# Selective-scan layer with routed experts: statistics of the second normalisation, the copy of delta times u and the carried state move off VectorE; scans lose their padded columns

**Trace summary.** One profiled execution on the slowest core, in us unless ns is written; L12 is line 12 of the kernel. 1 busy time (PEld: TensorE's weight loads), 2 busy tenths in 40 slices (PEclk: granted clock), 3 DMA queues, 4 the chain that ended last, 5 costly groups with the idle time before them and its releaser, 6 DMA issues.

```text
span 6731.5 us, 83024 instructions
## 1 busy us (share of the span) xinstructions
PE 5280.1 (78%) x27178; PEld 4287.8 (64%) x27178; DVE 4892.8 (73%) x3802; ACT 3787.8 (56%) x8026; POOL 3641.7 (54%) x1871
## 2 busy tenths in 40 slices
PE   7999966676766676666767676765299999999999
PEld 5777745555555555555555555554288888888888
DVE  6666659999999999999999999997823323322332
ACT  3444447777777777777777777774023323332332
POOL 1111138888888888888888888885211111111111
PEclk9999976677777777777777777777699999999999
DMA  2333232222222222222222222222012212221220
GB/s 96 103 100 104 96 97 62 69 68 71 69 64 73 63 74 64 75 66 72 67 69 69 69 71 63 72 66 74 7 24 73 71 31 66 73 76 21 75 72 7
DMA packets 385307, 454.72 MB, mean 68 GB/s; under 512 B 30387, under 2 KB 312115, under 8 KB 384530
## 3 DMA queue, kind: packets, MB, share of 16 engines
q1 hardware_dynamic: 364946, 414.84, 21.4%
q0 software_dynamic: 20096, 36.68, 2.9%
HBM read 332.12 MB, written 122.88 MB: 68 GB/s over the span
## 4 chain that ended last, share of the span: by engine, by line
PE 28%; POOL 24%; issue 23%; DVE 9%; POOLq 1%; ACT 0%; DVEq 0%; DMA 0%; SPq 0%; ACTq 0%
POOL buffer L598 11%; POOL buffer L613 5%; PE banks L1392 4%; PE banks L1393 4%; PE banks L1394 4%; PE banks L1374 4%; PE banks L1376 4%; PE banks L1375 4%; DVE buffer L1552 3%; DVE banks L1541 3%; POOL buffer L630 2%; POOL buffer L606 2%; POOL buffer L588 2%; POOL buffer L618 2%; PE banks L1357 1%
## 5 line engine op out<-in xcount | busy, mean ns | idle before, releaser
L598 POOL TENSOR_TENSOR buffer<-buffer 128x2048 f32<-128x2048 f32 x512 | 2136.0, 4172 | 425.6 <-ACT buffer L909 423.9
L1552 DVE TENSOR_TENSOR_SCAN buffer<-buffer,banks 128x2056 f32<-128x2056 f32 x512 | 2271.1, 4436 | 52.4 <-DVE banks L1541 10.8
L1210 PE MATMUL banks<-buffer 128*128 128x128 f32 x8192 | 1536.6, 366 | 630.9 <-POOL buffer L598 629.6
L1210 PEld LDWEIGHTS banks<-buffer 128*128 128x128 f32 x8192 | 1397.5, 195 | 789.3 <-POOL buffer L598 773.9
L917 ACT ACTIVATE buffer<-buffer 128x256 f32<-128x256 f32 x4096 | 1683.6, 494 | 0.0
L1541 DVE TENSOR_TENSOR banks<-banks,buffer 128x2048 f32<-128x2048 f32 x512 | 1174.9, 2295 | 0.0
L763 POOL DMA_INDIRECT out_dram<-buffer x80 | 130.4, 1630 | 1578.2 <-DVE buffer L1829 1207.6
L1085 ACT ACTIVATE buffer<-banks,buffer 128x256 f32<-128x256 f32 (+1 forms) x640 | 296.6, 466 | 1194.4 <-PE banks L1376 1194.4
L1374 PE MATMUL banks<-buffer 128*128 128x256 f32 (+1 forms) x2560 | 713.3, 279 | 1.5 <-DVE buffer L1788 1.5
L1376 PE MATMUL banks<-buffer 128*128 128x256 f32 (+1 forms) x2560 | 713.0, 279 | 0.0
L1375 PE MATMUL banks<-buffer 128*128 128x256 f32 (+1 forms) x2560 | 712.4, 278 | 0.0
(11 more groups left out here) (207 smaller groups left out, 9096.4 us busy)
## 6 DMA issues: line engine op xcount, KB each, us to landing
buffer<-xdbl_d SPq DMA_DIRECT2D x256, 384.0 KB, 6.8
buffer<-in_w SPq DMA_DIRECT2D x64, 1024.0 KB, 7.6
z_d<-buffer SPq DMA_DIRECT2D x32, 1024.0 KB, 5.8
u_d<-buffer SPq DMA_DIRECT2D x32, 1024.0 KB, 5.9
buffer<-u_d SPq DMA_DIRECT2D x256, 128.0 KB, 2.2
buffer<-xdbl_d SPq DMA_DIRECT2D x128, 256.0 KB, 4.8
buffer<-z_d SPq DMA_DIRECT2D x256, 128.0 KB, 2.1
buffer<-in_x SPq DMA_DIRECT2D x32, 512.0 KB, 4.7
```

The source lines that it names most:

```text
L598: pool.tensor_tensor(hv, hv, Crep[b][:, h * HN:(h + 1) * HN, :], ALU.mult)\
L1210: ins = pe.matmul(yT_ps[:, a * P:(a + 1) * P], seg(hb[(2 * c + h) % 4])[:, k, 1 + a * P:1 + (a + 1) * P], ident, start=False, stop=(h == 1 ...
L1552: dve.tensor_tensor_scan(hb[(2 * c + h) % 4], dA[h], banks[:, 0:HN * SEG], 0.0, ALU.mult, ALU.add)\
```

**Old kernel.**

| | before |
|---|---|
| median of 3 | 6734.1 us |
| profiled execution, its own time | 6733.19 us |
| profiled span | 6731.5 us |
| busy share of the span: PE / DVE / ACT / POOL | 78% / 73% / 56% / 54% |
| TensorE clock, mean granted | 0.844 |

**Reference program.**

```python
# Mamba layer: DIM 512, D_INNER 1024, D_STATE 16, L = 4096 tokens in each of 2 batches
def step(h, inp):
    u_t, d_t, b_t, c_t = inp
    dA = jnp.exp(d_t[..., None] * A)
    dBu = (d_t * u_t)[..., None] * b_t[:, None, :]
    h = dA * h + dBu
    y = jnp.einsum('bdn,bn->bd', h, c_t)
    return (h, y)
...
x = x + _L0_conv_ref(_ln_c(x), ...)        # norm, in_proj, conv, silu, scan, gate, out_proj
t = _to_tokens(x)
t = t + _L0_ffn_ref(_ln_t(t), ...)         # 8 experts, top 2, capacity 1.2, exact gelu
def _ln_t(v, eps=1e-5):
    m = jnp.mean(v, axis=-1, keepdims=True)
    s = jnp.var(v, axis=-1, keepdims=True)
    return (v - m) / jnp.sqrt(s + eps)
```

**Patch.** The change has five parts, all in stage B. (1) bn_stats and bn_aggr on VectorE go; ScalarE's copy of each token tile also sums its rows, one more ScalarE instruction makes the mean, and two Square activations with row sums give the variance. (2) The copy of delta times u to PSUM moves from VectorE to ScalarE and takes 16 more columns along. (3) Those 16 columns are the first decay times the carried state, made by a small exponential on ScalarE and a small product on GpSimd; VectorE adds them to the first column of the scan's input in one scalar_tensor_tensor, which takes the place of the copy of the carried state. (4) The scan has 8 segments of 256 columns and not of 257. (5) In the waits ahead of the scan and of its inputs the order changes, so that the semaphore of the instruction just before comes last.

```diff
-        du = [arena.take(TC) for _ in range(2)]
-        dA = [arena.take(HN * SEG) for _ in range(2)]
-        hb = [arena.take(HN * SEG) for _ in range(4)]
+        du = [arena.take(TC + NS) for _ in range(2)]
+        dA = [arena.take(HN * TC) for _ in range(2)]
+        hb = [arena.take(HN * TC) for _ in range(4)]
+        first_dA = [arena.take(NS) for _ in range(2)]
...
+        du_ps, carried_ps = bank[4][:, 0:TC], bank[4][:, TC:TC + NS]
+        du_carried_ps = bank[4][:, 0:TC + NS]
...
+        ACT_SPREAD = (13, 14)
...
# GpSimd, input_u
-                pool.tensor_tensor(du[c % 2], delta[b][:, c, :], u_t[r], ALU.mult).then_inc(sem("B_du"), 1)
+                pool.tensor_tensor(du[c % 2][:, 0:TC], delta[b][:, c, :], u_t[r], ALU.mult).then_inc(sem("B_du"), 1)
+                pool.wait_ge(sem("B_first_decays"), n + 1)
+                at_least(pool, sem("B_state_kept"), 2 * (n + 1 - NB * CI))
+                pool.tensor_tensor(du[c % 2][:, TC:TC + NS], first_dA[c % 2], state[:, b, c, :], ALU.mult)\
+                    .then_inc(sem("B_first_made"), 1)
...
# ScalarE
+            def first_decays(q, b, c):
+
+                n = NB * CI * q + CI * b + c
+                if c in (0, HC):
+                    act.wait_ge(sem("B_delta_made"), 2 * (2 * q + b) + 1 + c // HC)
+                at_least(act, sem("B_first_made"), n - 1)
+                act.activation(first_dA[c % 2], A_neg[:, c * NS:(c + 1) * NS], ACT.Exp, scale=delta[b][:, c, 0:1])\
+                    .then_inc(sem("B_first_decays"), 1)
+
+            def move_du(q, b, c):
+
+                n = NB * CI * q + CI * b + c
+                act.wait_ge(sem("B_first_made"), n + 1)
+                act.wait_ge(sem("B_du"), n + 1)
+                at_least(act, sem("B_started"), 2 * n)
+                act.activation(du_carried_ps, du[c % 2], ACT.Copy).then_inc(sem("B_du_moved"), 1)
...
-                act.activation(x1[:, a, :], out_ps, ACT.Copy).then_inc(sem("B_x1_copied"), 1)
+                act.activation(x1[:, a, :], out_ps, ACT.Copy, accum_out=x_sum[:, a:a + 1]).then_inc(sem("B_x1_copied"), 1)
+
+            def token_mean(q, b):
+
+                act.wait_ge(sem("B_x1_copied"), TT * (2 * q + b + 1))
+                act.activation(tok_mean, x_sum, ACT.Copy, scale=1.0 / DIM).then_inc(sem("B_mean"), 1)
+
+            def spread(q, b, a, scratch):
+
+                g = 2 * q + b
+                if a == 0:
+                    act.wait_ge(sem("B_mean"), g + 1)
+                act.activation(scratch, x1[:, a, :], ACT.Square, scale=-1.0, bias=tok_mean[:, a:a + 1],
+                               accum_out=sq_sum[:, a:a + 1]).then_inc(sem("B_spread"), 1)
...
                         decays(q, b, c, h)
+                        if h == 0:
+                            move_du(q, b, c)
+                        elif c < CI - 1:
+                            first_decays(q, b, c + 1)
+                        elif not last:
+                            first_decays(*after(q, b), 0)
...
# VectorE
-            def move_du(q, b, c):
-
-                n = NB * CI * q + CI * b + c
-                dve.wait_ge(sem("B_du"), n + 1)
-                at_least(dve, sem("B_started"), 2 * n)
-                dve.tensor_tensor(du_ps, one.broadcast_to([P, TC]), du[c % 2], ALU.mult)\
-                    .then_inc(sem("B_du_moved"), 1)
...
-                at_least(dve, sem("B_scanned"), m)
-                at_least(dve, sem("B_state_kept"), m + 1 - 2 * NB * CI)
-                dve.tensor_tensor(dbu[:, :, 0], one.broadcast_to([P, HN]), state[:, b, c, h * HN:(h + 1) * HN],
-                                  ALU.mult).then_inc(sem("B_carried"), 1)
                 if h == 0:
                     dve.wait_ge(sem("B_du_moved"), n + 1)
-                dve.tensor_tensor(dbu[:, :, 1:SEG],
-                                  du_ps.rearrange("p (o t) -> p o t", o=1).broadcast_to([P, HN, TC]),
-                                  Brep[b][:, h * HN:(h + 1) * HN, :], ALU.mult).then_inc(sem("B_started"), 1)
+                at_least(dve, sem("B_scanned"), m)
+                states = slice(h * HN, (h + 1) * HN)
+                dve.scalar_tensor_tensor(out=dbu[:, :, 0], in0=Brep[b][:, states, 0], scalar=du_ps[:, 0:1],
+                                         in1=carried_ps[:, states], op0=ALU.mult, op1=ALU.add)\
+                    .then_inc(sem("B_carried"), 1)
+                dve.tensor_tensor(dbu[:, :, 1:TC],
+                                  du_ps[:, 1:TC].rearrange("p (o t) -> p o t", o=1).broadcast_to([P, HN, TC - 1]),
+                                  Brep[b][:, states, 1:TC], ALU.mult).then_inc(sem("B_started"), 1)
...
                 dve.wait_ge(sem("B_carried"), m + 1)
+                dve.wait_ge(sem("B_decays"), m + 1)
                 dve.wait_ge(sem("B_started"), m + 1)
-                dve.wait_ge(sem("B_decays"), m + 1)
-
-                dve.tensor_tensor_scan(hb[(2 * c + h) % 4], dA[h], banks[:, 0:HN * SEG], 0.0, ALU.mult, ALU.add)\
+
+                dve.tensor_tensor_scan(hb[(2 * c + h) % 4], dA[h], banks[:, 0:HN * TC], 0.0, ALU.mult, ALU.add)\
                     .then_inc(sem("B_scanned"), 1)
...
-                        if not first and s in DVE_STATS:
-                            statistics(*before(q, b), DVE_STATS.index(s))
-                            if s == DVE_STATS[-1]:
-                                aggregate(*before(q, b))
```

More of the change, by code:

```diff
@@ L96, in metaformer_layer @@
     HN = NS // 2
-    SEG = TC + 1
     TT = TC // P
@@ L196, in metaformer_layer @@
         tnT = [arena.take(DIM) for _ in range(TT)]
-        bst = arena.take(TT * 6)
-        mv = arena.take(TT * 2)
+        x_sum = arena.take(TT)
+        sq_sum = arena.take(TT)
+        tok_mean = arena.take(TT)
+        variance = arena.take(TT)
         rs = arena.take(TT)
@@ L202, in metaformer_layer @@
         ln_c = [arena.take(TT) for _ in LN_CONSTANTS]
-        dbu = banks[:, 0:HN * SEG].rearrange("p (n t) -> p n t", n=HN)
-        one = banks[:, HN * SEG:HN * SEG + 1]
-        du_ps = banks[:, 5 * 512 - TC:5 * 512]
+        dbu = banks[:, 0:HN * TC].rearrange("p (n t) -> p n t", n=HN)
+        du_ps, carried_ps = bank[4][:, 0:TC], bank[4][:, TC:TC + NS]
+        du_carried_ps = bank[4][:, 0:TC + NS]
         yT_ps, y_ps = bank[5], bank[6][:, 0:TC]
@@ L235, in metaformer_layer @@
         LOG_STEPS = len(LOG_SQUARES) + 2
-        B_CONSTANTS = 6 + 2 * len(LOG_SQUARES) + 1 + len(LN_CONSTANTS)
-        DVE_STATS = (10, 12)
-        POOL_EPS = 12
+        B_CONSTANTS = 5 + 2 * len(LOG_SQUARES) + 1 + len(LN_CONSTANTS)
+        ACT_SPREAD = (13, 14)
         POOL_NEWTON = 14
@@ L596, in times_c @@
                 pool.wait_ge(sem("B_state_kept"), m + 1)
-                hv = seg(hb[(2 * c + h) % 4])[:, :, 1:SEG]
+                hv = seg(hb[(2 * c + h) % 4])
                 pool.tensor_tensor(hv, hv, Crep[b][:, h * HN:(h + 1) * HN, :], ALU.mult)\
@@ L636, in keep_logits @@
                     .then_inc(sem("B_logits_kept"), 1)
[L638 to L643, removed]
             def refine_rstd(q, b):
                 g = 2 * q + b
+                pool.wait_ge(sem("B_stats"), g + 1)
                 pool.wait_ge(sem("B_rs"), g + 1)
@@ L669, in group_b @@
                         if not first:
-                            if s == POOL_EPS:
-                                guard_variance(*before(q, b))
                             if s == POOL_NEWTON:
@@ L701, in _ @@
             keep_logits(STEPS - 1, 0, 0, y_sb[0])
-            guard_variance(STEPS - 1, 1)
             refine_rstd(STEPS - 1, 1)
@@ L908, in keep_state @@
                 act.wait_ge(sem("B_scanned"), m + 1)
-                act.activation(state[:, b, c, h * HN:(h + 1) * HN], seg(hb[(2 * c + h) % 4])[:, :, TC], ACT.Copy)\
+                act.activation(state[:, b, c, h * HN:(h + 1) * HN], seg(hb[(2 * c + h) % 4])[:, :, TC - 1], ACT.Copy)\
                     .then_inc(sem("B_state_kept"), 1)
@@ L916, in decays @@
                 for n in range(HN):
-                    ins = act.activation(seg(dA[h])[:, n, 1:SEG], delta[b][:, c, :], ACT.Exp,
+                    ins = act.activation(seg(dA[h])[:, n, 1:TC], delta[b][:, c, 1:TC], ACT.Exp,
                                          scale=A_neg[:, c * NS + h * HN + n:c * NS + h * HN + n + 1])
                 ins.then_inc(sem("B_decays"), 1)
+            def first_decays(q, b, c):
[11 more added lines that the diff above has]
+                act.activation(du_carried_ps, du[c % 2], ACT.Copy).then_inc(sem("B_du_moved"), 1)
             def skip(q, b, c):
@@ L960, in copy_x1 @@
                 act.wait_ge(sem("B_out_done"), TT * (2 * q + b) + a + 1)
-                act.activation(x1[:, a, :], out_ps, ACT.Copy).then_inc(sem("B_x1_copied"), 1)
+                act.activation(x1[:, a, :], out_ps, ACT.Copy, accum_out=x_sum[:, a:a + 1]).then_inc(sem("B_x1_copied"), 1)
[8 more added lines that the diff above has]
```

(33 more changed lines are left out.)

**After the run.** Faster: a run takes 1.2% less time than it did.

The changed kernel takes 6654.85 us (median of 4, 6654.34 to 6655.83) against 6734.12 us: a ratio of 0.9882, 95% interval 0.9865 to 0.9900, 79 us faster. The forecast was 102 us.

What follows compares the result with a forecast made beforehand. Stage B was taken as bound by VectorE (busy 978 of 1000 us); gains of 43, 48, 13 and 20 us against costs of 10, 2 and 10 us gave 102 us less, 6632 us, between 6592 and 6670 us.

Steps and rivals of the forecast that it cites:

- The copy: VectorE's copy of delta times u, stage B: worth only 0.17 us from scan to scan, in 256 tiles 43 us.
- the statistics: VectorE's statistics instructions and aggregations in stage B: 0.89 plus 0.6 us, so 1.5 us in each of 32 groups, 48 us.
- waits for ScalarE: VectorE waiting for ScalarE, which now delivers the copy in PSUM: 10 us against the gain, called the weak point.
- the end of the stage: End of stage B: some 2 us against the gain.
- Eight columns fewer: VectorE's scan and product in stage B: 0.017 and 0.009 us less, 512 times both, 13 us gained.
- The order of the waits: VectorE's idle time, about 0.16 us in each half: the order may give back 0.04 us of it, 20 us.
- The scalar_tensor_tensor: VectorE in stage B: may cost 0.02 us more than the copy it replaces, 10 us against the gain.
- The strongest case against the change: ScalarE's copy 0.5 us too late in each of 256 tiles, 128 us, time about 6760 us; slower overall given 0.04.
- GpSimd: GpSimd in stage B: gains 16 small columns' work for each tile and stays below VectorE.

**Why the prediction was right in direction and size, and which terms were off.**

The kernel went from 6734.1 to 6654.9 us, 79 us less; the forecast was 102 us less. The main cause: stage B is a chain of 512 scans on VectorE (a half is one scan with what VectorE does for its input), and the change took two kinds of instructions out of it. The distance between scans fell from 7.19 to 7.02 us in 256 halves (43 us, the copy of delta times u), and from 7.43 and 7.96 to 7.02 us in two halves of each of 31 groups (42 us, the statistics). With the statistics put back on VectorE the kernel takes 6691.4 us and not 6654.9 us; with the copy put back it takes 6738.0 us. In a half that had neither copy nor statistics all the rest of the change comes to nothing, 7.02 us before and after, and it costs 9 us at the start of the stage. Part of the closeness is luck: the forecast set 12 us against the gain for waits for ScalarE and for the end of the stage, which cost nothing, and left out the 9 us at the start.

- **The copy is worth its distance, not its busy time.** The forecast took 0.17 us for it, the difference of two distances from scan to scan, though the instruction is busy for 0.41 us. Those halves did go from 7.19 to 7.02 us, with all parts of the change in them together. One caution belongs to it: with the copy put back on VectorE ahead of an instruction that reads its result, the distance grew by 0.34 us, and the kernel was 83 us slower and not 43. So 0.17 us is the price of the copy among the instructions of the kernel before only.
- **The statistics.** Forecast 48 us, measured 42 us in the trace and 36.5 us by putting them back. The half with only one statistics instruction was put at 0.6 us above a plain one without a row; it was 0.41 us (7.43 - 7.02). The other, put at 0.89 us from one row, was 0.94 us on average, and there were 31 such groups in the chain of scans and not 32.
- **Eight columns fewer.** Forecast 13 us, measured 15 us: the scan went from 4436 to 4421 ns and the product with B from 2295 to 2281 ns, 512 times each.
- **The order of the waits.** Forecast 20 us back, 0.04 us in each of 512 halves. In a half without copy the two gaps fell together from 0.21 to 0.17 us, which is those 0.04 us, but in opposite parts: the gap behind the scan went from 0.12 to 0.04 us, that ahead of it from 0.09 to 0.13 us. In the 256 halves with the copy the gap ahead of the scan grew in the same way, and what the order did behind the scan cannot be told from the copy's leaving. With the old order put back in the source, the gap ahead of the scan was 0.09 us again and the gap behind it 0.13 us in every second half only, and the kernel took 6659.7 us, 5 us more. So 20 us is not shown by a run. The order in the source is not that of the compiled program, in which the wait for the product came last ahead of the scan before the change and no longer after it; the last section has the numbers.
- **The scalar_tensor_tensor, the one instruction whose price was most off.** The forecast gave it 0.02 us more than the copy of the carried state that it replaced, 10 us in 512 halves. From its start to the start of the next instruction it is 0.15 us, against 0.08 us for the old one in a half without copy and 0.13 us in a half with it: 256 x (0.065 + 0.022) = 22 us. In a half without copy and statistics it took all that the columns and the waits had given. Columns, waits and this instruction together were forecast to give 13 + 20 - 10 = 23 us; such a half stayed at 7.02 us, so they gave nothing.
- **The start of the stage.** The forecast had 2 us for the end of the stage, which cost nothing (2091.7 us before and 2090.9 us after from the last scan on), and no term for its start, which cost 9 us: the first small exponential (a tile's first decay, which the copied columns need) waited 4.93 us for GpSimd with ScalarE's second softplus half queued behind it, and the first copy stood behind eight decays. With both set right the first scan began at 964.0 and not 971.8 us, and the kernel took 6647.8 us. The forecast looked at the steady state and not at how the new order fills the pipeline.
- **Waits for ScalarE at the turn of a group.** Forecast 10 us, measured none. The distance at the turn is 7.02 us, and the trace has no wait of VectorE for another engine between 1100 and 4500 us. The strongest case against the change, a copy that comes 0.5 us late in every tile, did not occur, though ScalarE is busy 840 us in 1000.
- **GpSimd.** The forecast had it gain only a small product, and cost nothing. Its large one, the scan's result times C, also went from 4172 to 4537 ns, which put it at 970 us in 1000. That cost nothing: with C kept in spaced rows the product took 4170 ns, GpSimd 918 us, and the kernel 6655.0 us as against 6654.9 us.

By parts of the trace: 43 us in the halves with the copy, 42 us in those with statistics, some 1 us in all others, 9 us lost at the start and 1 us gained at the end make 78 of the 78.6 us by which the profiled spans differ, each rounded.

**What to carry to other kernels.**

Price an instruction on the engine that sets the pace by the distance from one long instruction to the next, with it and without it, and ask what the instruction behind it reads: the copy (256 columns, busy 0.41 us) was worth 0.17 us ahead of one that did not need it, and with 272 columns (busy 0.42 us) 0.34 us ahead of one that did. A replacement that does more in one instruction has to be priced the same way, from start to next start. When work moves to another engine, follow the first pass through the pipeline too, and after a change that gains nothing look at the turn of the loops before giving the idea up: moved alone, the statistics seemed to be worth nothing, and with 18 tiny instructions more in the loop they gave 40 us.

**What the runs showed of the hardware.**

- **A loop's turn can cost a fetch of instructions.** With the statistics alone moved, the trace has 281 instructions of VectorE in one iteration of its loop, and it lost 3.2 us at each of 13 turns, with 203 packets in the instruction queue, 2 or 3 of them at each turn. With 18 tiny instructions more, 299 as in the kernel before, nothing was lost and 139 packets were moved, none at a turn; with 231, as in the kernel after, nothing either, with 153 packets, and the same with 246, 249 and 263. So it is not the length alone. The Trainium skill, Runtime: NRT & Kernel Launch, section Instruction fetch mechanics, says that instructions are fetched in blocks of 256, that an engine like VectorE holds two such blocks, and that a taken branch to a block outside of those two waits for a fetch. The trace agrees in that packets and idle time come together, right behind the branch. By blocks of 256, a body of 281 instructions lies in two blocks or in three, by where it starts. The body of 299 started 6 instructions later in the program and ended 24 later, which is enough if a boundary lies between the two starts; that this is the reason is argued and not shown, as no run here shows where the boundaries lie. So the time of one such kernel can hide 42 us of something that has no part in what is tested.
- **GpSimd's two-input product depends on how its operands are laid out.** 2048 f32 columns took 4537 ns where all operands are one contiguous run, 4533 ns with two of them (the scan's result and the product) shifted by one column, and 4170 ns where C lies in rows 257 columns apart; in the kernel before, the other two operands lay so, and it took 4172 ns. The Trainium skill, GPSIMD Engine Reference, section Performance versus the Vector engine, gives 4497 ns for a tensor_tensor add of 2048 f32, near the contiguous form here. Why spaced rows are faster stays open.
- **Where a wait stands in the compiled program matters, and that is not its place in the source.** The records of VectorE's sequencer, the unit that hands it instructions, show it in all ten kernels. Behind a scan without a copy next, the next instruction began 0.04 us after the scan's end whenever it carried the wait for the scan itself, and at least 0.09 us after it, mostly 0.10 to 0.13 us, where the sequencer took that wait first and the instruction carried another. Ahead of it, inside the loop, the scan always carries the wait for the small instruction that writes its first columns, and the sequencer takes the wait for the product with B, the instruction just before, and that for ScalarE's decays in one step. Where that step has the decays first and the product last, the gap is 0.09 us, as in the kernel before; where it has the product first and the decays, long passed, last, the gap is 0.13 us, as in the kernel after. The source of the kernel after names the product's last, but the compiled step has it first. So the change did behind the scan what it was meant to do, and ahead of it the opposite. An estimate from these gaps: the product's wait last in the compiled step would give 512 x 0.04 = 20 us more; it was not tried.
